# One order of steps for all engines, or an order for each, with the PSUM banks divided in three

**Profiler page.** The page is one execution under the profiler, slowest core; times in us unless marked ns, Lnnn a source line. Parts: engine busy times, 40 slices in busy tenths (PEclk is TensorE's granted clock), DMA queues, the critical chain, the costliest instruction groups (busy, mean ns, idle before and its releaser), DMA issues.

```text
span 750.3 us, 15300 instructions
## 1 busy us (share of the span) xinstructions
PE 635.0 (85%) x5200; PEld 470.2 (63%) x5200; DVE 483.4 (64%) x2185; ACT 402.3 (54%) x965; POOL 155.4 (21%) x213
## 2 busy tenths in 40 slices
PE   2477788889898898989899998989898988979686
PEld 2256656657676767667676767666676767667444
DVE  4313648676767767586757777685867676764653
ACT  2044373747465564838464655748374746547142
POOL 6003030313121121303131221313031312211000
PEclk9569999999999999999999999999999999999667
DMA  5905143332416152433415161424334150600200
GB/s 118 320 21 137 43 102 94 99 96 61 116 37 149 47 136 64 109 94 97 105 47 124 35 156 47 125 76 108 95 92 111 52 132 23 156 25 12 64 18 19
DMA packets 74077, 66.84 MB, mean 89 GB/s; under 512 B 38913, under 2 KB 65041, under 8 KB 71057
## 3 DMA queue, kind: packets, MB, share of 16 engines
q1 hardware_dynamic: 74000, 65.88, 33.9%
HBM read 49.14 MB, written 15.99 MB: 87 GB/s over the span
## 4 chain that ended last, share of the span: by engine, by line
PE 38%; DVE 31%; issue 13%; ACT 10%; DMA 4%; POOL 2%; SPq 0%; DVEq 0%; ACTq 0%; POOLq 0%
DVE masked L946 11%; DVE m L882 8%; PE bank_a L389 7%; PE bank_b L514 5%; PE bank_c L572 4%; PE bank_b L389 3%; PE bank_d L389 3%; ACT L753 2%; DVE p L965 2%; PE bank_c L389 2%; ACT up L753 2%; ACT p L804 2%; ACT p L772 2%; DVE m L946 2%; PE bank_c L562 2%
## 5 line engine op out<-in xcount | busy, mean ns | idle before, releaser
L946 DVE CUSTOM_DVE_ANT_0 masked<-bank_c,m_l 128x128 f32<-128x128 f32 x512 | 113.2, 285 | 28.2 <-issue 26.7
L725 ACT ACTIVATE p<-bank_a 128x512 f32<-128x512 f32 x128 | 70.8, 596 | 59.1 <-PE bank_a L458 59.0
L965 DVE TENSOR_TENSOR p<-bank_c,m_s 128x512 f32<-128x512 f32 x128 | 82.3, 685 | 27.3 <-PE bank_c L562 27.2
L882 DVE TENSOR_REDUCE m<-bank_a 128x2 f32<-128x512 f32 x128 | 81.0, 683 | 18.4 <-PE bank_a L440 18.0
L772 ACT ACTIVATE p<-p 128x512 f32<-128x512 f32 x128 | 74.0, 624 | 10.8 <-DVE p L965 10.6
L440 PE MATMUL bank_a<-k0s,q0s 97*128 97x256 bf16 x256 | 48.9, 284 | 27.2 <-DMA k0s<-k0d 14.7
L514 PE MATMUL bank_b<-w_down,up 128*128 128x256 f32 x256 | 61.4, 383 | 6.3 <-ACT up L753 6.3
L389 PEld LDWEIGHTS bank_b<-n_t,w_up 128*128 128x128 f32 x512 | 60.2, 196 | 5.5 <-ACT n_t L746 5.2
L458 PE MATMUL bank_a<-q0s,k0s 100*128 100x128 bf16 x512 | 49.4, 226 | 16.7 <-ACT p L725 10.2
L389 PE MATMUL bank_b<-n_t,w_up 128*128 128x128 f32 x512 | 61.6, 280 | 1.7 <-ACT n_t L746 1.7
L514 PEld LDWEIGHTS bank_b<-w_down,up 128*128 128x128 f32 x256 | 47.2, 189 | 20.6 <-ACT up L753 13.2
(11 more groups left out here) (164 smaller groups left out, 1289.7 us busy)
## 6 DMA issues: line engine op xcount, KB each, us to landing
q1s<-q1d SPq DMA_DIRECT2D x48, 192.0 KB
k0d<-k0p SPq DMA_DIRECT2D x16, 384.0 KB, 2.8
k0s<-k0d SPq DMA_DIRECT2D x16, 384.0 KB, 4.4
h_t<-in_both_t SPq DMA_DIRECT2D x16, 256.0 KB, 3.0
k0s<-k0d SPq DMA_DIRECT2D x16, 256.0 KB, 5.1
q0d<-q0p SPq DMA_DIRECT2D x16, 192.0 KB, 2.3
q0s<-q0d SPq DMA_DIRECT2D x16, 192.0 KB, 2.8
q1d<-q1p SPq DMA_DIRECT2D x16, 192.0 KB, 2.3
```

Of the source, the lines that this page charges most:

```text
L725: act.activation(p0[:, s, 4 * g:4 * g + 4, :].rearrange("p h q -> p (h q)"), tile("a", u, k)[:, :], ACT.Exp, scale=1.0 / D0).then_inc(read ...
L882: dve.tensor_reduce(m0[:, 2 * n:2 * n + 2], tile("a", u, A_S + n)[:, :].rearrange("p (h n) -> p h n", h=2), AX_X, ALU.max, negate=True).th ...
L946: ins = dve.tensor_tensor_reduce(masked[:, n % 2, g, :], tile("c", u, C_S + n)[:, g * P:(g + 1) * P], m_l[:, slot, :], 1.0, LOWEST, ALU.ad ...
L965: dve.tensor_tensor(p1[:, kv * G1:(kv + 1) * G1, :], tile("c", u, C_ST + kv)[:, :].rearrange("p (g s) -> p g s", g=G1), m_s[:, u % SLOTS, ...
```

**Old kernel.**

| | before |
|---|---|
| time, median of 3 runs | 757.16 us (751.3 to 758.01) |
| the profiled execution | 752.12 us, span 750.3 us |
| mean granted clock of TensorE | 0.945 |
| busy: TensorE matmul | 635.0 us (85%) |
| busy: TensorE weight load | 470.2 us (63%) |
| busy: VectorE | 483.4 us (64%) |
| busy: ScalarE | 402.3 us (54%) |
| busy: GpSimd | 155.4 us (21%) |

**Computes.**

```python
# L0: attention of x over [ctx, x], 16 heads of 16, then RMS norm, MLP with gelu, residual
q = latents @ q_w + q_b;  kv = concatenate([ctx, latents]) @ kv_w + kv_b
attn = softmax(where(mask, einsum(q, k) / 16, -inf));  y = einsum(attn, v) @ out_w + out_b + latents
x = gelu(rmsnorm(y) @ mlp_w1 + b1) @ mlp_w2 + b2 + latents          # 256 -> 1024 -> 256
# L1: grouped attention of x over ctx, 32 query heads on 8 key heads of 8, then layer norm
x = layernorm(softmax(einsum(x @ Wq + bq, ctx @ Wk + bk) / sqrt(8) + mask) @ v @ Wo + bo + x)
# L2: attention over the 256 features (16 channels of query and key), residual
x = einsum(Wv @ ctx + bv, softmax(einsum(Wq @ x + bq, Wk @ ctx + bk))) + x
# L3: one-headed attention of x over ctx, residual times alpha
x = x + alpha * softmax(einsum(w_q x, w_k ctx) / 16) @ (w_v ctx) @ w_o
```

**Patch.**

`ROUND` is replaced by `TURNS`. For each step it gives a place on each engine that takes part, and `STARTS` shifts these places by one period of about 10,000 for each sample. `PLAN` becomes one sorted list per engine, so that a step may stand elsewhere in VectorE's order than in TensorE's. The places are only sorted; nothing waits for a time. The steps `a_scores`, `a_weights`, `c_scores` and `c_weights` now hold one tile each, eight to a sample in place of four. The banks are divided 2 (a), 3 (b and d together) and 3 (c), `masked` gets a third slot, and all "d" tiles are named "b", numbered from 8. `fuse` and `d_context` on TensorE gain a wait for the weights. The computation is the same.

```diff
-BANKS = {"a": 2, "b": 2, "c": 2, "d": 2}
+BANKS = {"a": 2, "b": 3, "c": 3}
...
-LOAD, FIRST, SECOND, THIRD, FOURTH, FIFTH = 0, 1, 2, 3, 4, 5
-ROUND = [
-    (FOURTH, "d_scale"), (SECOND, "b_down", 1), (SECOND, "b_add"), (SECOND, "b_turn"), (THIRD, "c_weights", 3),
-    (FIRST, "a_residual"), (FIRST, "b_residual"), (FIFTH, "d_output"), (SECOND, "b_project"), (SECOND, "fuse"), (FOURTH, "d_turn"),
-    (SECOND, "b_stack"), (THIRD, "c_attend"), (FIRST, "a_scores", 0), (FOURTH, "d_context_values"),
-    (FIRST, "a_scores", 1), (THIRD, "c_turn"), (FIRST, "a_scores", 2), (FOURTH, "d_attend"), (FIRST, "a_scores", 3),
-    (FIRST, "a_split"), (THIRD, "c_join"), (FOURTH, "d_context_keys"), (THIRD, "c_out"), (FOURTH, "d_x"),
-    (FIRST, "a_maxima"), (THIRD, "c_norm", 0), (THIRD, "c_norm", 1), (FOURTH, "d_text_scores"), (THIRD, "c_norm", 2),
-    (FIRST, "a_values"), (THIRD, "d_load"), (SECOND, "c_scores", 0), (FIRST, "a_weights", 0), (FIRST, "a_weights", 1),
-    (SECOND, "c_scores", 1), (FIRST, "a_weights", 2), (FIRST, "a_weights", 3), (SECOND, "c_scores", 2), (LOAD, "a_load"),
-    (FIRST, "a_attend"), (SECOND, "c_scores", 3), (FIRST, "b_keys"), (FIRST, "a_turn"), (SECOND, "c_split"),
-    (LOAD, "a_project", 0), (FIRST, "a_join"), (SECOND, "c_residual"), (FIRST, "b_load"), (THIRD, "d_context", 0),
-    (THIRD, "d_query"), (SECOND, "c_maxima"), (FIRST, "a_out"), (FIRST, "a_norm"), (LOAD, "a_project", 1),
-    (FIRST, "b_keep"), (THIRD, "d_context", 1), (FIRST, "b_norm"), (THIRD, "d_scores"), (SECOND, "c_weights", 0),
-    (FIRST, "b_up", 0), (LOAD, "a_stack"), (FIRST, "b_up", 1), (FOURTH, "d_text"), (LOAD, "start"),
-    (SECOND, "c_weights", 1), (LOAD, "a_gather"), (FIRST, "b_split"), (FIRST, "b_down", 0), (SECOND, "c_weights", 2),
+D_K, D_V, D_KK, D_VV, D_Q, D_S, D_PT, D_PV, D_XT, D_S3, D_PT3, D_OUT = 8, 9, 10, 11, 12, 13, 15, 16, 17, 18, 19, 20
+
+
+
+STARTS = (
+    0, 10008, 19997, 30019, 39994, 49989, 60018, 70008, 79974, 89996, 99960, 109988, 120011, 129994, 139966,
+    149967,
+)
+TURNS = [
+    ("a_load", (), dict(sp=0)),
+    ("start", (), dict(pe=9425, act=2495, dve=7934, pool=9899, sp=3209)),
+    ("a_project", (0,), dict(pe=8716, act=8618, dve=8949, pool=8842)),
+    ("a_project", (1,), dict(pe=9363, act=9765, pool=9956)),
+    ("a_stack", (), dict(dve=10705, pool=11853)),
+    ("a_gather", (), dict(sp=13168)),
+    ("a_scores", (0,), dict(pe=14268, dve=14278)),
+    ("a_scores", (1,), dict(pe=14284, dve=14294)),
+    ("a_scores", (2,), dict(pe=14508, dve=14503)),
+    ("a_scores", (3,), dict(pe=14768, dve=14772)),
+    ("a_scores", (4,), dict(pe=14897, dve=14939)),
+    ("a_scores", (5,), dict(pe=14946, dve=14987)),
+    ("a_scores", (6,), dict(pe=15009, dve=15050)),
+    ("a_scores", (7,), dict(pe=15072, dve=15083)),
+    ("b_keys", (), dict(pe=15128, act=15635)),
+    ("a_split", (), dict(dve=15191)),
+    ("a_maxima", (), dict(pe=15498, dve=15467, sp=15953)),
+    ("a_values", (), dict(pe=15585, dve=15910)),
+    ("a_weights", (0,), dict(pe=16321, act=16317)),
+    ("a_weights", (1,), dict(pe=16359, act=16359)),
+    ("a_residual", (), dict(pool=16792)),
+    ("a_weights", (2,), dict(pe=16867, act=16813)),
+    ("a_weights", (3,), dict(pe=17115, act=17111)),
+    ("a_weights", (4,), dict(pe=17427, act=17128)),
+    ("a_weights", (5,), dict(pe=17596, act=17596)),
+    ("a_weights", (6,), dict(pe=17727, act=17628)),
+    ("a_weights", (7,), dict(pe=17926, act=18045)),
+    ("b_residual", (), dict(pool=18426)),
+    ("a_attend", (), dict(pe=18680, act=18501)),
+    ("a_turn", (), dict(pe=18777, dve=18787)),
+    ("a_join", (), dict(pe=19190, act=18965)),
+    ("a_out", (), dict(pe=19200, act=19503, dve=19444)),
+    ("a_norm", (), dict(dve=19630, pool=19694)),
+    ("b_keep", (), dict(pe=19691, dve=20567)),
+    ("b_norm", (), dict(pe=20339, act=19925)),
+    ("fuse", (), dict(pe=20745, act=19926)),
+    ("b_split", (), dict(dve=20834, pool=23047)),
+    ("b_up", (0,), dict(pe=20889, act=20886)),
+    ("b_up", (1,), dict(pe=21629, act=21086)),
+    ("b_down", (0,), dict(pe=21866)),
+    ("b_down", (1,), dict(pe=21888)),
+    ("b_load", (), dict(sp=21931)),
+    ("b_add", (), dict(dve=21987)),
+    ("b_turn", (), dict(pe=23051, act=22166)),
+    ("b_project", (), dict(pe=23496, act=23668, pool=23285)),
+    ("b_stack", (), dict(dve=23998, pool=26004, sp=25192)),
+    ("c_scores", (0,), dict(pe=26227, dve=26500)),
+    ("c_scores", (1,), dict(pe=26539, dve=26549)),
+    ("c_scores", (2,), dict(pe=26579, dve=26589)),
+    ("c_residual", (), dict(pool=26991)),
+    ("c_scores", (3,), dict(pe=27348, dve=27355)),
+    ("c_scores", (4,), dict(pe=27496, dve=27449)),
+    ("c_scores", (5,), dict(pe=27825, dve=27836)),
+    ("c_scores", (6,), dict(pe=28133, dve=27976)),
+    ("c_scores", (7,), dict(pe=28380, dve=28311)),
+    ("c_split", (), dict(dve=28706)),
+    ("c_maxima", (), dict(pe=28995, dve=28909, sp=29842)),
+    ("c_weights", (0,), dict(pe=30015, act=30123, dve=30025)),
+    ("c_weights", (1,), dict(pe=30289, act=30370, dve=30619)),
+    ("c_weights", (2,), dict(pe=30638, act=30718, dve=30641)),
+    ("c_weights", (3,), dict(pe=30751, act=31151, dve=30762)),
+    ("c_weights", (4,), dict(pe=31397, act=31366, dve=31407)),
+    ("c_weights", (5,), dict(pe=31771, act=31771, dve=31802)),
+    ("c_weights", (6,), dict(pe=32129, act=32509, dve=32903)),
+    ("c_weights", (7,), dict(pe=33065, act=33470, dve=33075)),
+    ("c_attend", (), dict(pe=34103, act=34360)),
+    ("c_turn", (), dict(pe=34614, dve=34557)),
+    ("c_join", (), dict(pe=34981, act=34977)),
+    ("c_out", (), dict(pe=35282, dve=35618)),
+    ("c_norm", (0,), dict(dve=35646)),
+    ("c_norm", (1,), dict(dve=35750)),
+    ("c_norm", (2,), dict(dve=36058, pool=36306)),
+    ("d_load", (), dict(sp=37289)),
+    ("d_context", (0,), dict(pe=38097, act=38169)),
+    ("d_query", (), dict(pe=38489, act=38485)),
+    ("d_scores", (), dict(pe=38971, act=39033, dve=38981)),
+    ("d_scale", (), dict(dve=39539)),
+    ("d_context", (1,), dict(pe=39758, dve=39964)),
+    ("d_turn", (), dict(pe=43282, act=43808)),
+    ("d_attend", (), dict(pe=44445, dve=45377)),
+    ("d_context_values", (), dict(pe=44715, act=45025)),
+    ("d_x", (), dict(pe=45638, act=45638)),
+    ("d_context_keys", (), dict(pe=45921, act=45921)),
+    ("d_text_scores", (), dict(pe=51708, act=51227, dve=51719)),
+    ("d_text", (), dict(pe=53181, dve=53192)),
+    ("d_output", (), dict(pe=53634, dve=53644, sp=54319)),
 ]
 
 
-
-PLAN = [(r - lag, name, args) for r in range(UNITS + FIFTH) for lag, name, *args in ROUND if 0 <= r - lag < UNITS]
+PLAN = {engine: [turn[1:] for turn in sorted((STARTS[u] + at[engine], u, name, args) for u in range(UNITS) for name, args, at in TURNS if engine in at)]
+        for engine in ("pe", "act", "dve", "pool", "sp")}
...
-        def each_round(eng, steps):
-
-            for u, name, args in PLAN:
-                if name in steps:
-                    steps[name](u, *args)
+        def each_turn(eng, plan, steps):
+
+            for u, name, args in plan:
+                steps[name](u, *args)
...
-        masked = sb("masked", [P, 2, G1, P])
+        masked = sb("masked", [P, BANKS["c"], G1, P])
...
-            def a_weights(u, pair):
+            def a_weights(u, n):
                 slot = u % SLOTS
-                if pair == 0:
+                if n == 0:
                     pe.wait_ge(s_m0_stack, 16 * (u + 1))
-                s = pair // 2
-                for g in (pair % 2 * 2, pair % 2 * 2 + 1):
-                    k = A_ST + 4 * s + g
-                    wait_bank(pe, "a", u, k)
-                    for h in range(4 * g, 4 * g + 4):
-                        mm = pe.matmul(tile("a", u, k)[:, (h % 4) * P:(h % 4 + 1) * P], k0s[0:R0, slot, h, s * P:(s + 1) * P],
-                                       q0s[0:R0, slot, h, :], start=True, stop=True)
-                    mm.then_inc(made["a"], 1)
+                s, g = n // 4, n % 4
+                k = A_ST + n
+                wait_bank(pe, "a", u, k)
+                for h in range(4 * g, 4 * g + 4):
+                    mm = pe.matmul(tile("a", u, k)[:, (h % 4) * P:(h % 4 + 1) * P], k0s[0:R0, slot, h, s * P:(s + 1) * P],
+                                   q0s[0:R0, slot, h, :], start=True, stop=True)
+                mm.then_inc(made["a"], 1)
 
...
-            def c_scores(u, pair):
+            def c_scores(u, n):
                 slot = u % SLOTS
-                if pair == 0:
+                if n == 0:
                     landed(dve, s_masks1, u, 2)
                     before(dve, s_m1, 5 * u)
-                for n in (2 * pair, 2 * pair + 1):
-                    wait_made(dve, "c", u, C_S + n)
-                    dve.memset(spare[:, n + 1:n + 2], 0.0)
-                    for g in range(G1):
-                        ins = dve.tensor_tensor_reduce(masked[:, n % 2, g, :], tile("c", u, C_S + n)[:, g * P:(g + 1) * P], m_l[:, slot, :], 1.0, LOWEST,
```

(96 more changed lines are left out.)

170 lines of the change are left out of this document (82 added, 88 removed).

**Estimate beforehand.** TensorE was taken to bound the kernel's middle, idling about 10%. Waits removed, about 2.2 us a sample, less 0.8 and 0.3 added, net about 1.1, over 15 samples 17 us: 757 - 17 = 740 us, range 718 to 764.

**After the run.** New time over old: 0.970, so faster.

The changed kernel takes 732.34 us (731.0 to 734.38, 4 runs) against 755.71 us before (751.3 to 758.01, 4 runs). The ratio is 0.970, with a 95% interval of 0.9646 to 0.9753: 23 us or 3.0% faster.

The account below looks back on a forecast made before the run.

Parts of the forecast that it names:

- b_down to b_turn: TensorE's wait between these MLP steps, 0.62 us a sample; c_weights 6, about 0.3 us, now stands between as cover.
- b_up to b_down: TensorE's wait between b_up 1 and b_down, 0.44 us a sample; d_text_scores and c_weights 5 now stand between.
- d_x to d_text_scores: TensorE's wait between these steps, 0.39 us a sample; half a round now lies between them.
- a_turn to a_join: TensorE's wait between these steps, 0.55 us a sample; d_scores and c_maxima now lie between.
- some of those for the probabilities: Part of TensorE's waits for p, counted with the four named waits in the 2.2 us taken away.
- a_out: Added cost on TensorE: following a_join at once, it waits for a copy and the hand-overs, about 0.8 us.
- the crowded tiles of c_scores: Last c_scores tiles stand closer; VectorE needs 1.47 us for each, the third bank covers most, 0.3 us charged.
- the third bank: Extra bank for c_scores, claimed to cover most of the wait for VectorE's 1.47 us a tile; 0.3 us left charged.
- The other side: Rival: MLP, L2, L3 on three banks stall TensorE 2 us or more a sample, about 772 us; over 1% slower at 0.22.

**Why the prediction was right, and where it was off.**

**The forecast and the main cause.** The forecast was 740 us (718 to 764), 17 us faster; measured were 732.3 against 755.7 us, ratio 0.970 (0.9646 to 0.9753). The cause is the one named: TensorE, which bounds the middle of the kernel, idles less between dependent steps, 2.7 us a sample where it idled 4.1, at an unchanged 37.3 to 37.4 us of work. A sample takes 40.0 us where it took 41.5, and 15 x 1.44 = 22 us holds the whole gain; the fill grew by 1.1 us and the drain by 0.2. In four samples in a row at a granted clock of 1.00 it is the same, 39.8 us in place of 41.2, so the clock is not the cause. One part of it was misjudged: the new order does this only because L1's attention has a third bank.

**What the cover removed: nearly right.** The forecast took 2.2 us a sample from named waits: b_down to b_turn, b_up to b_down, d_x to d_text_scores, a_turn to a_join, and some of those for the probabilities. Per sample the waits of TensorE went from 0.61 to 0.33 us at b_turn, from 0.43 to nothing at b_down, from 0.39 to nothing at d_text_scores, from 0.54 to 0.06 at a_join and from 0.83 to 0.19 for ScalarE's exponentials; with two smaller ones that is 2.4 us. At b_turn the changed kernel itself shows what cover is worth: its samples' periods differ a little, so that in five of 16 samples two tiles of c_weights stand between b_down and b_turn, in ten one, and in the first none. With two the wait is 0.18 us, with one 0.40, with none 0.59 (0.62 in the kernel before): each tile takes about 0.22 us off. Taking the cover out shows it more coarsely: with d_text_scores and three tiles of c_weights moved behind b_turn the kernel took 766.2 us, but of the 2.2 us of waits that a sample gained, only 1.1 stood at b_down and b_turn; the rest came from the moved steps standing close together. One detail was incomplete. The kernel before already had d_text and two tiles of c_weights between b_up and b_down. From the end of the first half of b_up to b_down ScalarE needs some 2.8 us, its table load of 1.28 us in it. Before, 2.4 us of that held work and 0.44 was waited; in the changed kernel, with a tile of c_weights between the halves (started at 537.07 us) and b_down at 539.90, all of it holds work; in the kernel with the cover taken out 0.88 us of it is waited.

One of the named waits went for another reason than the forecast's. It put the end of a_join's wait down to d_scores and c_maxima, which now lie behind a_turn. But before, eight matmuls of a_project (1.06 us) lay there, and from the end of a_turn to the start of a_join there are now 0.90 us where there were 1.44: less cover, and still no wait. What changed is when VectorE is free. TensorE made the last tiles of c_scores between a_attend and a_turn, and now makes them ahead of a_attend. a_turn on TensorE and VectorE's first instruction on its result, before and in the changed kernel:

```profile
461.20 0.60 PE L477 MATMUL bank_a<-ident,o0t 128*128 128x128 f32 x4
462.38 0.25 DVE L898 RECIPROCAL rc<-bank_a 128x16 f32<-128x16 f32 x1
```

```profile
488.06 0.60 PE L551 MATMUL bank_a<-ident,o0t 128*128 128x128 f32 x4
488.70 0.26 DVE L968 RECIPROCAL rc<-bank_a 128x16 f32<-128x16 f32 x1 [0.45 <-PE bank_a L551]
```

Before, VectorE was still at the maxima of those tiles and came 0.58 us late; now it is through with them and starts 0.04 us after the result. These 0.54 us are more than the 0.48 by which the wait fell, so the forecast had the size of this term right for a wrong reason, which is luck. It is the order and not the banks: the wait stays at 0.56 us a sample in the old order on the new banks, and is 0.06 in the new order on the old ones.

**What it added: right in sum, wrong in place.** The forecast charged 0.8 us for a_out, which now follows a_join at once, and 0.3 for the crowded tiles of c_scores. Measured: 0.46 us at a_out, nothing at c_scores, 0.24 at c_weights. Two costs were not foreseen. The last tiles of a_scores stand closer, and their wait for VectorE's maxima rose from 0.41 to 0.80 us; a_maxima stands sooner behind them and waits 0.43. Together 1.5 us, so the named waits net -0.9 us a sample where -1.1 was forecast. Yet the sample fell by 1.4. Over four undisturbed samples, 0.95 us of 1.39 are listed waits, 0.33 are idle time in pieces that the list of waits doesn't name, and 0.11 lie in the matmuls' own recorded time. The forecast left these out: it named 17 us, its terms as measured would have given 14, and 20 (profiled) to 23 (medians) were gained.

**The term that was mis-sized: the third bank.** The forecast said that the third bank covers most of the stall of c_scores, and charged the rest; it gave the bank no price of its own. With the new order and the old division the kernel took 757.6 us, with two banks for L1's attention and four for MLP, L2 and L3 together 756.3: all of the gain gone in both (in usual samples, those at a granted clock of 1.00 throughout, 1.2 of the 1.4 us; the rest is clock, fill and drain). TensorE then waits for VectorE to free a bank before the third tile of c_scores and before two tiles of c_weights, (5.6 + 8.7) / 9.8 samples = 1.5 us a sample where three banks leave 0.24, and a usual sample takes 41.0 us in place of 39.8. By usual samples the new banks alone give 0.2 us (41.2 to 41.0), the new order alone gives 0.2, and both together 1.4: about 1 us a sample belongs to neither alone. In time, the banks alone are worth 14 us (740.8 us), and the order on top of them another 8.5. These times mislead: of the 11 us that the banks alone gain in the profile, 6 lie in the drain, where the same 457 matmuls took 65.0 us in place of 72.6 at a mean granted clock of 0.85 in place of 0.79. The order on top of them saves 17.6 us in the samples and gives back 6.2 in the drain, where the clock is 0.79 again, and 2.1 in the fill.

**Two more conditions of the gain.** With the second tile of each pair behind the first again, new banks kept, the kernel took 748.9 us: 16 of the 23 us hang on the single tiles, some 10 of them in usual samples (40.5 us each in place of 39.8). With VectorE and ScalarE made to follow TensorE's order it took 887.6 us, so this order of TensorE cannot be shared by all. Among the reasons is that it alternates exponentials and gelus: ScalarE then loads its tables 63 times in place of 33, 1283 ns each, with b_down waiting 2.3 us for it, about a quarter of the listed waits. Of the 11 us that a sample grew by, 5 are matmuls at a granted clock of 0.87 to 0.93. The Trainium skill, ScalarE: Activation LUTs, Rules for kernel authors, says to do all functions of one table set before switching; this case's trace agrees. That section budgets about 2.7 us for a switch; here the measurement is less, and decides: in the kernel before, an exponential ends at 554.08 us, the load runs from 554.10 to 555.38 and the first gelu starts at 555.39, 1.3 us in all.

**The other side did not come.** The strongest rival was that MLP with L2 and L3 on three banks would stall TensorE by 2 us or more a sample. In the changed kernel, 220 to 640 us, none of TensorE's listed waits is for a reader that has to free one of those banks: what remains there is b_turn's wait for x (0.33 us), a dependence of data. With four banks for them and two for L1's attention, TensorE's waits are those of the new order on the old division, row for row. Against the change only two are shorter: that for ScalarE's exponentials (0.19 us) is gone, as it is with the old division, and that of b_turn is 0.28. It showed in small only with the steps of two tiles, where b_up waited 0.49 us a sample for the bank that b_keep had filled.

**What stays open.** The 0.33 us a sample of unnamed idle time is not assigned to steps. That the old order on the new banks drained 6 us faster is clock, but why the clock held there is not known.

**What to carry to other kernels.**

An order for the in-order engines and the division of the PSUM banks are one choice: tested apart, the order here was worth nothing and the banks 1.9%, over half of it granted clock in the drain; together they were worth 3.0%. Compare such kernels by undisturbed samples as well as by time (0.2, 0.2 and 1.4 us a sample here). When steps are interleaved more finely, count the banks that the slowest reader leaves filled, and give the third one to the group whose tiles TensorE makes faster than they are read (0.39 us against 1.47 here; no other group was tried with a third). Fill the gaps behind dependent steps from the list of TensorE's waits, but check in the new order which steps have been moved together, since each such neighbour is a new wait of 0.2 to 0.6 us. Look at the reader's side too: a wait can go because VectorE is free when the result comes, and not because more work covers it on TensorE. And keep ScalarE's own order grouped by function.

**What the runs showed of the hardware.**

**The granted clock falls under a busy TensorE.** Windows of 4 us in the kernel before, where one sample took 42.5 us among samples of 41.2, and the same steps four samples later:

```profile
368.00:372.00 4.00, 3.52 (x39) 2.62 (x38) 3.32 (x24) 2.56 (x6) 0.29 (x1) 1.00 0.64 197
372.00:376.00 4.00, 3.46 (x51) 2.83 (x52) 3.13 (x34) 2.36 (x5) 0.00 (x0) 0.72 0.03 7
376.00:380.00 4.00, 4.00 (x72) 3.71 (x64) 1.97 (x23) 0.96 (x2) 0.00 (x0) 0.85 0.00 0
...
536.00:540.00 4.00, 2.99 (x39) 2.12 (x39) 3.61 (x37) 3.71 (x7) 0.00 (x0) 1.00 0.63 166
540.00:544.00 4.00, 3.76 (x90) 3.39 (x88) 2.68 (x29) 1.42 (x4) 0.00 (x0) 1.00 0.02 4
```

The means of 0.72 and 0.85 are stretches at 1.2 GHz among others at 2.4. TensorE had been busy 3.52 of 4 us before them, with no gap over 0.45 us from 366 us on, and the same steps, with the same waits up to there, kept 1.00 four samples later. The Trainium skill, TensorE: Matmul & The Clock Gate, Part 1, ties the lower level to an engine that has been idle, and tells of a kernel in which frequent short idle pieces between groups of matmuls made it fall. One fall in the drain of the kernel before agrees with the first: from 700 to 704 us TensorE was busy 1.48 of 4 us, at a mean of 0.68, and from 704 us on it was granted 0.50. In the dips shown here the idle pieces were short, and the same ones brought a fall in one sample and none four samples later, so neither account says which sample dips. With the new order on the old banks there were three (from 420 to 424 us at 0.50 under 4.00 us busy of 4), in samples of 42.7, 43.7 and 43.7 us against 41.0; the changed kernel shows none between 100 and 648 us. It would fit that its four times spread over 3.4 us and the ten of the new order on the old banks over 9.6, but with so few runs that is not shown. What sets the dips off was not found.

**What a hand-over costs where nothing stands in between.** Two steps follow their producer at once. b_turn in the kernel before waits 0.62 us behind b_down, while VectorE makes x, and a_out in the changed kernel waits 0.47 us behind a_join, while ScalarE copies f0t (384 ns of it). With one tile of c_weights in front b_turn waited 0.40 us, and with two 0.18.
